# Two issuing queues by batch, TensorE's own second parts, and a re-ordered start and end in an attention and feed-forward kernel

## The chip, the cores and the metric

One core of one Trainium2 chip runs the whole program in one launch. The metric is the device time of an execution in microseconds; the figure for a kernel is the median of its runs. A profiled execution is one more run, of which the trace shows every instruction.

## What is computed

The inputs are x and a context, each 8 batches of 256 rows and 512 columns. Attention here is a causal convolution: products of pairs of context rows are convolved with a kernel of 512 taps for each of 32 heads, then multiplied with the normalised rows of x and summed. A gated feed-forward layer follows. Cut to what matters:

```python
def _L0_xattn_ref(k, v, q, ssm_kernel, D, head_dim):    # k = v = context, q = layernorm(x)
    kv = jnp.einsum('bhil,bhjl->bijhl', k_, v_)
    y = jnp.fft.irfft(jnp.fft.rfft(kv, n=2 * L) * jnp.fft.rfft(ssm_kernel, n=2 * L), n=2 * L)[..., :L]
    out = y + kv * D[None, None, None, :, None]
    return jnp.einsum('bijhl,bhil->bjhl', out, q_)

def _L0_ffn_ref(h_shard, w_gate_up, w_down):
    gate, up = jnp.split(jnp.einsum('bsh,oh->bso', h_shard, w_gate_up), 2, axis=-1)
    return jnp.einsum('bsi,hi->bsh', jax.nn.silu(gate) * up, w_down)

x = x + _L0_xattn_ref(ctx, ctx, _layernorm(x), ssm_kernel, D, 8)
x = x + _L0_ffn_ref(_layernorm(x), w_gate_up, w_down)
```

## The kernel before

Rows are worked on in 8 steps (n) of 32 rows from every batch, as two blocks (bb) of 128 partitions. A step holds 4 heads. The 32 heads fill slots s = 0 to 31. The feed-forward layer runs as 32 passes p, each over one of 8 groups of 256 inner columns and over two steps at once (512 columns); pass p stands in slot s = p + 9 (LAG is 9). So slots 0 to 8 are attention alone, slots 9 to 31 hold a head and a pass, and after that there are passes alone. `acc` holds x and later the sums, and goes out from there.

A head in slots 0 to 9 goes through `convolve` (line 892): POOL makes the pair products `kv` (`pair_products`, L481 and L483) from the transposed context `cT`; TensorE multiplies four row blocks j = 0 to 3 with 1, 2, 3 and 4 Toeplitz matrices cut from the reversed kernel (L899, from `toep`, loaded from the DRAM copy `kpad`); ScalarE copies each block from PSUM into `ysb` (`evac_y`, L543 to L545); VectorE multiplies with the queries (`products`, L690 to L699) and sums (`reduce`, L712). The blocks alternate between two PSUM banks, so block j waits until ScalarE has emptied block j - 2. Later heads use a cheaper scheme (`convolve_few`), which the change leaves alone. `kv` and `ysb` are double-buffered, and POOL waits for the products two heads back.

All transposes (L863) go through two PSUM banks taken in turn, in an order written out in `t_order`; a transposed block may be written when the block two earlier has been emptied (`t_release`). Context (c), queries (q), attention output (o), hidden rows (h) and weight blocks (w) share them.

Feed-forward operands are carried as two rounded parts, the sum of which is the value: ScalarE rounds the first from PSUM (`round_h`, `round_w`), VectorE subtracts it from PSUM to get the second (`split_h` L763, `split_w` L768). Every product is then three matmuls (`PARTS`). The product of gate and up (L776) is rounded by ScalarE (L602) and its second part comes from POOL (`split_a`, L504). `gate_up` (L960) and `down` (L981) use banks 0 and 1, and 2 and 3.

The order on each engine is the order in which the code is written, slot by slot; there is no scheduler. In slots 5 and 7 the first four weight blocks are prepared. Hidden rows of step n are transposed two slots after its four heads are done, later at the end of the slot (`closing`). SP issues almost all DMAs, each row block in four pieces, one for each batch; a wait in its queue holds all that stands behind it. Before the first head TensorE runs `warm` (L990), transposes of a matrix with itself.

## Time and profile before

| | |
|---|---|
| median of 3 runs | 746.96 us (746.92 to 747.98) |
| profiled execution | 747.16 us, span 745.4 us |
| TensorE matmuls busy | 722.3 us, 97% |
| VectorE busy | 409.1 us, 55% |
| ScalarE busy | 242.6 us, 33% |
| POOL busy | 237.3 us, 32% |
| first feed-forward matmul | at 84.26 us |
| last issue ends | at 743.7 us |

The span runs from the first to the last instruction of the profiled execution; what its time has beyond the span, 1.8 us, lies around the program. Engines work side by side, so only time in which the engine that sets the end waits can be won. Times in the timeline are counted from the span's start.

### The profile page before, as it was taken

Reading aid. Unit: us, or ns where it says so; the run is one execution under the profiler, and the core shown is the slowest. Engines: PE = TensorE matmul, PEld = TensorE weight load, DVE = VectorE, ACT = ScalarE, POOL = GpSimd, SP = SyncE. Lnnn points to the kernel's source line nnn. Section 1 sums busy time; section 2 is a strip of 40 time slices with the busy share of each in tenths; the row PEclk is TensorE's granted clock in tenths of the full one; section 3 lists DMA queues with packets and bytes.
Section 4 is the critical chain, followed back from the end, with each engine's and each line's share of the span. In section 5 each row is a group of like instructions: output and inputs, shape, how many; then the busy total and the mean of one; then the engine's idle time right before and its main releaser. Section 6 shows DMA issues by size and latency. Waiting matters only on the chain.

```text
span 745.4 us, 9223 instructions
## 1 busy us (share of the span) xinstructions
PE 722.3 (97%) x3342; PEld 590.0 (79%) x3342; DVE 409.1 (55%) x517; ACT 242.6 (33%) x687; POOL 237.3 (32%) x198
## 2 busy tenths in 40 slices
PE   8996999999999999999999999999999999999996
PEld 7674788878888878888888888888888888888884
DVE  3879687675675644747455564756544532222222
ACT  3555544444344332333233232332332111111110
POOL 3424243422442424442344233532441111211210
PEclk9999999999999999999999999999999999999999
DMA  4342676675756956754555555645544455455522
GB/s 148 107 128 68 204 276 224 199 262 209 247 183 208 307 206 225 231 181 135 192 193 187 205 194 156 230 137 170 194 180 169 170 198 197 173 213 219 224 76 56
DMA packets 55053, 139.43 MB, mean 187 GB/s; under 512 B 7552, under 2 KB 27008, under 8 KB 46816
## 3 DMA queue, kind: packets, MB, share of 16 engines
q1 hardware_dynamic: 50304, 113.60, 45.4%
q10 hardware_dynamic: 4704, 25.23, 8.8%
q8 instruction: 27, 0.44, 0.2%
q14 instruction: 18, 0.15, 0.1%
HBM read 109.25 MB, written 29.56 MB: 186 GB/s over the span
## 4 chain that ended last, share of the span: by engine, by line
PE 87%; DVE 4%; issue 3%; SPq 2%; ACT 2%; DMA 1%; POOL 1%; POOLq 0%; DVEq 0%; ACTq 0%
PE ps L960 46%; PE ps L981 22%; PE ps L911 11%; PE ps L863 5%; PE ps L899 3%; DMA toep<-kpad 1%; DVE oT L712 1%; DVE xn L741 1%; DVE prod L690 0%; DVE prod L694 0%; SPq L422 0%; SPq L359 0%; SPq L349 0%; SPq L415 0%; DVE acc L785 0%
## 5 line engine op out<-in xcount | busy, mean ns | idle before, releaser
L960 PE MATMUL ps<-hT_hi,gu_hi 128*128 128x512 f32 x512 | 213.3, 417 | 0.0
L504 POOL TENSOR_TENSOR a_lo<-a_full,a_hi 128x512 fp32r<-128x512 f32 x64 | 82.8, 1293 | 373.8 <-ACT a_hi L602 373.8
L960 PE MATMUL ps<-hT_hi,gu_lo 128*128 128x512 f32 x512 | 200.5, 392 | 0.0
L960 PE MATMUL ps<-hT_lo,gu_hi 128*128 128x512 f32 x512 | 199.8, 390 | 0.0
L785 DVE TENSOR_TENSOR acc<-ps,acc 128x512 f32<-128x512 f32 x128 | 88.0, 688 | 102.9 <-PE ps L981 102.9
L776 DVE TENSOR_TENSOR a_full<-ps,a_full 128x512 f32<-128x512 f32 x64 | 44.2, 691 | 164.3 <-PE ps L960 164.3
L960 PEld LDWEIGHTS ps<-hT_hi,gu_lo 128*128 128x128 f32 x512 | 96.1, 188 | 20.8
L960 PEld LDWEIGHTS ps<-hT_lo,gu_hi 128*128 128x128 f32 x512 | 96.3, 188 | 20.4
L960 PEld LDWEIGHTS ps<-hT_hi,gu_hi 128*128 128x128 f32 x512 | 96.2, 188 | 20.4 <-DVE hT_lo L763 0.2
L981 PE MATMUL ps<-d_hi,a_hi 128*128 128x512 f32 x256 | 105.1, 411 | 1.4 <-POOL a_lo L504 1.4
L543 ACT ACTIVATE ysb<-ps 128x256 f32<-128x256 f32 x128 | 49.8, 389 | 158.0 <-PE ps L911 126.3
L981 PE MATMUL ps<-d_hi,a_lo 128*128 128x512 f32 x256 | 100.0, 390 | 0.0
L981 PE MATMUL ps<-d_lo,a_hi 128*128 128x512 f32 x256 | 99.6, 389 | 0.0
L602 ACT ACTIVATE a_hi<-a_full 128x512 fp32r<-128x512 f32 x64 | 40.7, 636 | 147.1 <-DVE a_full L776 147.1
L595 ACT ACTIVATE a_full<-ps 128x512 f32<-128x512 f32 x64 | 38.3, 598 | 144.5 <-PE ps L960 144.5
L481 POOL TENSOR_TENSOR kv<-cT 128x1024 f32<-128x1024 f32 x32 | 60.7, 1897 | 42.0 <-DVE prod L699 33.0
L712 DVE TENSOR_REDUCE oT<-prod 128x256 f32<-128x2048 f32 x32 | 72.9, 2278 | 0.2
L911 PE MATMUL ps<-kv,toep 128*128 128x288 f32 x220 | 67.7, 405 | 0.0
L690 DVE TENSOR_TENSOR prod<-ysb,qT 128x1024 f32<-128x1024 f32 x32 | 47.0, 1470 | 33.2 <-ACT ysb L545 33.2
L981 PEld LDWEIGHTS ps<-d_hi,a_hi 128*128 128x128 f32 x256 | 48.1, 188 | 11.9 <-POOL a_lo L504 1.8
L981 PEld LDWEIGHTS ps<-d_hi,a_lo 128*128 128x128 f32 x256 | 48.1, 188 | 10.2
L981 PEld LDWEIGHTS ps<-d_lo,a_hi 128*128 128x128 f32 x256 | 48.1, 188 | 10.0
(61 smaller groups left out, 754.6 us busy)
## 6 DMA issues: line engine op xcount, KB each, us to landing
gu_hi<-gu_parts SPq DMA_DIRECT2D x24, 1024.0 KB, 6.5
gu_lo<-gu_parts SPq DMA_DIRECT2D x24, 1024.0 KB, 8.9
d_hi<-d_parts SPq DMA_DIRECT2D x24, 512.0 KB, 3.5
d_lo<-d_parts SPq DMA_DIRECT2D x24, 512.0 KB, 4.5
wnat<-in_L_ffn_w_gate_up SPq DMA_DIRECT2D x32, 256.0 KB, 3.4
gu_parts<-gu_hi ACTq DMA_DIRECT2D x8, 1024.0 KB, 3.9
gu_parts<-gu_lo ACTq DMA_DIRECT2D x8, 1024.0 KB, 6.8
toep<-kpad SPq DMA_DIRECT2D x22, 192.0 KB, 2.9
```

Of the source, the lines that this page charges most:

```text
L481: nc.gpsimd.tensor_tensor(od, _pattern(c, [(step_a, JB), (0, DIAG), (1, HD)]), _pattern(c, [(step_a, JB), (1, DIAG), (1, HD)]), ALU.mult)
L504: nc.gpsimd.tensor_tensor(lo, a_full[:, c, 0:columns(p)], hi.bitcast(F32), ALU.subtract).then_inc(a_split, 1)
L543: nc.scalar.activation(od[:, :, :, 0:HD], yd, ACT.Copy)
L595: nc.scalar.activation(a_full[:, c, 0:columns(p)], ps[:, GATE_BANK, 0:columns(p)], ACT.Silu).then_inc(silu_done, 1)
L602: nc.scalar.activation(a_part[p % 2][0][:, c * TILE:c * TILE + columns(p)], a_full[:, c, 0:columns(p)], ACT.Copy).then_inc(a_hi, 1)
L690: nc.vector.tensor_tensor(_pattern(prod[:, :], [(sp, JB), (st, DIAG), (2, HD)]), _pattern(y, [(YW, JB), (QW, DIAG), (1, HD)]), _pattern(q, ...
L712: nc.vector.tensor_reduce(o, p, AX_XY, ALU.add).then_inc(reduced, 1)
L776: nc.vector.tensor_tensor(a, ps[:, UP_BANK, 0:columns(p)], a, ALU.mult).then_inc(product_done, 1)
L785: nc.vector.tensor_tensor(to, ps[:, D_BANK + i % 2, :], to, ALU.add).then_inc(added, 1)
L911: return nc.tensor.matmul(ps[:, Y_BANK + bank, 0:w], t_block, x_block, start=start, stop=stop, skip_group_check=True)
L960: ins = nc.tensor.matmul(ps[:, UP_BANK if up else GATE_BANK, 0:columns(p)], w_gu[w % 2][a][:, at:at + P], hT_cols(b, steps[0], 0, columns( ...
L981: ins = nc.tensor.matmul(ps[:, D_BANK + i % 2, :], a_part[p % 2][a][:, c * TILE + q * P:c * TILE + (q + 1) * P], w_d[w % 2][b][:, c * 512: ...
```

## The change

The edits, in the order of the program:

- Start. x of step 0 is loaded for the first row block by ScalarE's queue, for the second by SP's, three quarters ahead of the first Toeplitz load; that load is cut in two halves, of which the first two row blocks need one (`toep_near`). x of step 1 is loaded before the other half of the kernel's differences, and the first weight blocks after head 2's Toeplitz load.
- The pair products of head 0 move from POOL to VectorE (`multiply_pairs`); row deviations of step 1 move there too; POOL's products for head 1 wait until the queries of step 0 are normalised.
- `warm` becomes ordinary f32 matmuls on zeros, 8 + 2 + 5 in place of 10 + 28 transposes.
- The four row blocks of a head in slots 0 to 9 get four banks: two of their own and the two of `down`.
- In slots 0 to 8 the second part of a weight or hidden block is made by TensorE: the transposes of a block count as one accumulation, then a matmul with minus the identity adds minus the first part in the same bank, and ScalarE copies what is left (`take_second`). This is for the four weight blocks of slots 5 and 7 and the two hidden blocks of step 0, whose transposes now stand between the head's row blocks in slot 6.
- In slots 12 and 16 (`closing_behind`) the hidden transposes stand behind the last gate-up block in place of ahead of it, on ScalarE and VectorE accordingly.
- End. `down_last` does the last pass with the first chunk of all four row blocks, then the second, in four banks. The last two steps are stored by SP for the first batches and by ScalarE's queue for the others.

The core of the diff (definitions of `seconds`, `hidden_between` and the copies of the same order on ScalarE are left out):

```diff
+        def y_bank(g, j):
+            return (Y_BANK, Y_BANK + 1, D_BANK, D_BANK + 1)[j]
+        def d_bank(p, i):
+            return D_BANK + (i % 2 if p < len(PASSES) - 1 else i - blocks_to[p])
...
+        def closing_behind(s):
+            return closing(s) if s - LAG < GROUPS else None
...
             sp.wait_ge(kp_ready, 2)
             sp.dma_start(kpad[:, 0:KROW], kp[:, 0:KROW]).then_inc(kpad_written, 16)
+            for b in range(BLOCK_BATCHES - 1):
+                load_first_x(1, b)
             sp.wait_ge(kpad_written, 16)
-            load_toep(0)
-            for bb in range(BB):
-                for b in range(BLOCK_BATCHES):
-                    sp.dma_start(batch_of(acc_of(0, bb), b), batch_rows(x, 0, bb, b)).then_inc(x_loaded[bb], 16)
+            sp.dma_start(toep[0][:, 2 * P:L], toeplitz(0, 2 * P, 2 * P)).then_inc(toep_near, 16)
+            load_first_x(1, BLOCK_BATCHES - 1)
+            sp.dma_start(toep[0][:, 0:2 * P], toeplitz(0, 0, 2 * P)).then_inc(toep_loaded[0], 16)
             load_toep(1)
+            load_x(1)
...
+            for n in (STEPS - 2, STEPS - 1):
+                sp.wait_ge(added, blocks_to[-1] - BB * (STEPS - 1 - n) - 1)
+                for b in range(BLOCK_BATCHES):
+                    sp.dma_start(batch_rows(out, n, 0, b), batch_of(acc_of(n, 0), b)).then_inc(stored, 16)
...
             def pair_products(g):
                 n, k = divmod(g, STEP_HEADS)
+                if g == 1:
+                    pool.wait_ge(q_normed, BB)
...
+            for b in range(BLOCK_BATCHES):
+                act.dma_start(batch_of(acc_of(0, 0), b), batch_rows(x, 0, 0, b)).then_inc(x_loaded[0], 16)
...
+            for n in (STEPS - 2, STEPS - 1):
+                act.wait_ge(added, blocks_to[-1] - BB * (STEPS - 1 - n))
+                for b in range(BLOCK_BATCHES):
+                    act.dma_start(batch_rows(out, n, 1, b), batch_of(acc_of(n, 1), b)).then_inc(stored, 16)
...
+            nc.vector.memset(oT[:, 0:P], 0.0).then_inc(nothing, 1)
...
+            dve.wait_ge(c_evac, BB)
+            multiply_pairs(nc.vector, 0)
             query_deviation(0)
             normalise_query(0)
+            dve.wait_ge(q_normed, BB)
+            query_deviation(1)
...
-                if closing(s) is not None:
-                    split_h(closing(s))
+                if closing_ahead(s) is not None:
+                    split_h(closing_ahead(s))
                 if p is not None:
                     multiply(p, 1)
+                if closing_behind(s) is not None:
+                    split_h(closing_behind(s))
...
+            def second_part(key):
+                if key[0] == "h":
+                    pe.wait_ge(h_hi, key[1] * BB + key[2] + 1)
+                    first = hT_of(0, *key[1:])
+                else:
+                    pe.wait_ge(w_hi, w_at[key[1:]] + 1)
+                    first = w_part(*key[1:], 0)
+                nc.tensor.matmul(ps[:, t_bank(*key), :], minus[:, :], first, start=False, stop=True,
+                                 skip_group_check=True).then_inc(second_ready, 1)
...
-                wait(pe, y_evac, y_at[g] + j - 1)
+                wait(pe, y_evac, y_at[g] + j + 1 - LB)
...
-                    nc.tensor.transpose(ps[:, GATE_BANK, 0:P], ident[:, :], ident[:, :])
+                    nc.tensor.matmul(ps[:, GATE_BANK, 0:P], oT[:, 0:P], oT[:, 0:P], start=True, stop=True)
+            def down_last(p):
+                w, i = PASSES[p][0], blocks_to[p]
+                pe.wait_ge(d_loaded[w % 2], 32 * ((w - GROUPS) // 2 + 1))
+                pe.wait_ge(y_evac, y_at[H])
+                for c in range(CHUNKS):
+                    pe.wait_ge(a_split, CHUNKS * p + c + 1)
+                    for q in range(BB * TILE_STEPS):
+                        if c == 0 and q < 2:
+                            pe.wait_ge(added, i + q - 1)
...
+            pe.wait_ge(nothing, 1)
+            warm(8)
             pe.wait_ge(ident_ready, 4)
-            warm(10)
             transpose_c(0)
-            warm(28)
+            warm(5)
+            pe.wait_ge(minus_ready, 1)
...
+                        if j == 1:
+                            for key in seconds(s):
+                                second_part(key)
+                        if j == 2 and hidden_between(s) is not None:
+                            transpose_h(hidden_between(s))
+                        if j == 3 and hidden_between(s) is not None:
+                            for bb in range(BB):
+                                second_part(("h", hidden_between(s), bb))
```

TensorE at the start of the program (`ident,cnat` are context transposes, `kv,toep` Toeplitz products), before:

```order
L990 MATMUL ps<-ident 128x128 x10
L863 MATMUL ps<-ident,cnat 128x128 x8
L990 MATMUL ps<-ident 128x128 x28
L899 MATMUL ps<-kv,toep 128x288 x6
L863 MATMUL ps<-ident,xn 128x128 x8
L899 MATMUL ps<-kv,toep 128x288 x24
```

and with the change:

```order
L1097 MATMUL ps<-oT 128x128 x8
L954 MATMUL ps<-ident,cnat 128x128 x4
L1097 MATMUL ps<-oT 128x128 x2
L954 MATMUL ps<-ident,cnat 128x128 x4
L1097 MATMUL ps<-oT 128x128 x5
L1006 MATMUL ps<-kv,toep 128x288 x6
L954 MATMUL ps<-ident,xn 128x128 x8
```

The warm-ups are fewer and of another kind, and stand ahead of, between and behind the two groups of transposes; what follows keeps its place.

TensorE in slots 5 to 7 (`wnat` are weight blocks, `xn` hidden rows or queries), before:

```order
L863 MATMUL ps<-ident,wnat 128x128 x8
L899 MATMUL ps<-kv,toep 128x288 x10
L863 MATMUL ps<-ident,cnat 128x128 x8
L863 MATMUL ps<-ident,xn 128x128 x8
L899 MATMUL ps<-kv,toep 128x288 x10
```

and with the change:

```order
L954 MATMUL ps<-ident,wnat 128x128 x8
L1006 MATMUL ps<-kv,toep 128x288 x3
L965 MATMUL ps<-gu_hi,minus 128x512 x2
L1006 MATMUL ps<-kv,toep 128x288 x3
L954 MATMUL ps<-ident,xn 128x128 x8
L1006 MATMUL ps<-kv,toep 128x288 x4
L965 MATMUL ps<-hT_hi,minus 128x512 x2
L954 MATMUL ps<-ident,cnat 128x128 x8
L1006 MATMUL ps<-kv,toep 128x288 x10
```

Head 6 is cut after its second and third row block; the hidden rows come ahead of the context, and four matmuls with minus the identity are new (two more stand in slot 8).

VectorE in slot 16 (`d_lo` are second parts of a down block, `hT_lo` of hidden rows), before:

```order
L768 TENSOR_TENSOR d_lo<-ps,d_hi 128x512 x2
L763 TENSOR_TENSOR hT_lo<-ps,hT_hi 128x4x128 x2
L776 TENSOR_TENSOR a_full<-ps,a_full 128x512
L712 TENSOR_REDUCE oT<-prod 128x32x8
L785 TENSOR_TENSOR acc<-ps,acc 128x512
```

and with the change:

```order
L848 TENSOR_TENSOR d_lo<-ps,d_hi 128x512 x2
L856 TENSOR_TENSOR a_full<-ps,a_full 128x512
L843 TENSOR_TENSOR hT_lo<-ps,hT_hi 128x4x128 x2
L792 TENSOR_REDUCE oT<-prod 128x32x8
L865 TENSOR_TENSOR acc<-ps,acc 128x512
```

The splits of the hidden rows change places with the product that follows the gate-up block.

## Rows read from the trace of the kernel before

**Rows 1.** The page, part 1: busy time, share, instructions of each engine.
```profile
PE 722.3 (97%) x3342; PEld 590.0 (79%) x3342; DVE 409.1 (55%) x517; ACT 242.6 (33%) x687; POOL 237.3 (32%) x198
```
**Rows 2.** Windows: length, then busy PE, PEld, DVE, ACT, POOL; clock, DMA share, GB/s.
```profile
11.80:84.26 72.46, 62.10 (x290) 45.64 (x288) 58.56 (x79) 39.65 (x145) 25.29 (x23) 1.00 0.35 110
```
**Rows 3.** Timeline of the start: start us, us, engine, line, operation, out<-in, [idle before].
```profile
6.75 5.26 PE L990 MATMUL ps<-ident 128*128 128x128 f32 x28
...
7.49 0.38 ACT L563 ACTIVATE cT<-ps 128x256 f32<-128x256 f32 x1
...
9.80 0.45 POOL L483 TENSOR_TENSOR kv<-cT 128x128 f32<-128x128 f32 x1
...
11.85 3.16 PE L899 MATMUL ps<-kv,toep 128*128 128x288 f32 x12
...
13.73 2.70 DVE L731 TENSOR_SCALAR xn<-acc,meanvar,rstd 128x512 f32<-128x512 f32 x2 [0.90 <-POOL rstd L498]
...
36.27 0.99 DVE L731 TENSOR_SCALAR xn<-acc,meanvar,rstd 128x512 f32<-128x512 f32 x2
```
**Rows 4.** Line 990 in two windows: duration ns min/median/max, first and last start.
```profile
L990 PEld LDWEIGHTS ps<-ident x12: 230/230/230, 6.5 to 8.9; 128*128 128x128 f32 x12
...
L990 PEld LDWEIGHTS ps<-ident x8: 140/140/195, 10.8 to 11.6; 128*128 128x128 f32 x8
```
**Rows 5.** DMA landings up to 30 us: the Toeplitz loads, then the kernel's rows.
```profile
DMA to landing us min/median/max: 3.2/3.2/4.7
...
kpad<-prod SPq DMA_DIRECT2D x1, 80.0 KB, 1.8
```
**Rows 6.** Timeline, heads 4 and 5.
```profile
40.45 3.66 PE L899 MATMUL ps<-kv,toep 128*128 128x288 f32 x14 [1.00 <-ACT ysb L545]
...
43.94 1.04 PE L863 MATMUL ps<-flip,oT 128*128 128x128 f32 x8
...
44.63 0.20 ACT L545 ACTIVATE ysb<-ps 128x32 f32<-128x32 f32 x1
...
44.82 5.10 PE L899 MATMUL ps<-kv,toep 128*128 128x288 f32 x20
...
44.97 1.23 DVE L690 TENSOR_TENSOR prod<-ysb,qT 128x1024 f32<-128x1024 f32 x1 [2.27 <-ACT ysb L545]
...
46.98 0.42 DVE L699 TENSOR_TENSOR prod<-ysb,qT 128x256 f32<-128x256 f32 x1
...
47.54 1.89 POOL L481 TENSOR_TENSOR kv<-cT 128x1024 f32<-128x1024 f32 x1 [4.72 <-DVE prod L699]
...
49.40 0.46 POOL L483 TENSOR_TENSOR kv<-cT 128x128 f32<-128x128 f32 x1
```
**Rows 7.** Waits from 11.8 to 84.3 us: us in total, times, longest.
```profile
PE ps L863 <- DVE xn L731: 2.5, 2, 1.6
...
PE ps L863 <- ACT qT L572: 1.2, 2, 0.9
```
**Rows 8.** TensorE's waits from 84 to 732 us; then timeline at slot 12, page groups.
```profile
PE ps L863 <- DVE d_lo L768: 2.9, 2, 1.5
...
167.70 1.20 ACT L579 ACTIVATE hT_hi<-ps 128x512 fp32r<-128x512 f32 x2 [1.43 <-PE ps L863]
...
168.34 1.29 DVE L763 TENSOR_TENSOR hT_lo<-ps,hT_hi 128x512 fp32r<-128x512 f32 x2 [0.84 <-ACT hT_hi L579]
...
L776 DVE TENSOR_TENSOR a_full<-ps,a_full 128x512 f32<-128x512 f32 x64 | 44.2, 691 | 164.3 <-PE ps L960 164.3
L602 ACT ACTIVATE a_hi<-a_full 128x512 fp32r<-128x512 f32 x64 | 40.7, 636 | 147.1 <-DVE a_full L776 147.1
```
**Rows 9.** Timeline of the end; a window there, columns as above; landing of the stores.
```profile
733.86 0.50 PE L981 MATMUL ps<-d_hi,a_hi 128*128 128x512 f32 x1 [1.43 <-POOL a_lo L504]
...
736.27 7.41 SPq L411 DMA_DIRECT2D out<-acc  x16
...
739.20 0.39 PE L981 MATMUL ps<-d_hi,a_lo 128*128 128x512 f32 x1
...
739.63 0.69 DVE L785 TENSOR_TENSOR acc<-ps,acc 128x512 f32<-128x512 f32 x1 [0.67 <-PE ps L981]
...
740.00:742.00 2.00, 0.00 (x0) 0.00 (x0) 0.32 (x1) 0.00 (x0) 0.00 (x0) 1.00 0.58 148
...
out<-acc SPq DMA_DIRECT2D x16, 64.0 KB, 1.7
```

More of the change, by code:

```diff
@@ L141, in xattn_ffn @@
         x_loaded = [sem(f"x_loaded{i}") for i in range(BB)]
+        toep_near = sem("toep_near")
+        nothing = sem("nothing")
         toep_loaded = [sem(f"toep_loaded{i}") for i in range(2)]
@@ L174, in xattn_ffn @@
         w_split = sem("w_split")
+        minus_ready = sem("minus_ready")
+        second_ready = sem("second_ready")
         gate_ready = sem("gate_ready")
@@ L260, in averaged @@
             n = s // STEP_HEADS + 1
-            return n if n < STEPS and s % STEP_HEADS == (1 if n < ACC_STEPS else 2) else None
+            return n if 1 < n < STEPS and s % STEP_HEADS == (1 if n < ACC_STEPS else 2) else None
         def few(g):
@@ L290, in prepared, with seconds, hidden_between @@
             return [(u, 2 * CHUNKS + e) for e in range(2)] if 0 <= u < GROUPS else []
+        def seconds(s):
+            return [("w",) + gu for gu in prepared(s - 1, 2)] if s < LAG else []
+        def hidden_between(s):
+            return hidden_of(s) if s < LAG else None
         w_order = [gu for s in range(SLOTS) for place in range(3) for gu in prepared(s, place)]
@@ L298, in xattn_ffn @@
             late = pass_of(s - 1) is None
+            if hidden_of(s) is not None:
+                t_order += [("h", hidden_of(s), bb) for bb in range(BB)]
             if context_of(s) is not None and late:
                 t_order += [("c", context_of(s), bb) for bb in range(BB)]
-            if hidden_of(s) is not None:
-                t_order += [("h", hidden_of(s), bb) for bb in range(BB)]
             t_order += [("w",) + gu for gu in prepared(s, 0)]
@@ L314, in xattn_ffn @@
         t_at = {key: i for i, key in enumerate(t_order)}
+        second_order = []
+        for s in range(LAG):
+            second_order += seconds(s)
+            if hidden_between(s) is not None:
+                second_order += [("h", hidden_between(s), bb) for bb in range(BB)]
+        second_at = {key: i for i, key in enumerate(second_order)}
         def t_bank(*key):
@@ L430, in _ @@
                     load_rows(s // STEP_HEADS + 1)
-                if s == 0:
-                    for i in range(WNAT):
-                        load_natural(i)
                 if pass_of(s) is not None and first_of[PASSES[p][0]] == p:
@@ L442, in _ @@
                     load_toep(s + 2)
+                if s == 0:
+                    for i in range(WNAT):
+                        load_natural(i)
                 for place in (1, 2):
@@ L449, in _ @@
                 for n in range(STEPS):
-                    second = n % TILE_STEPS if end[n] < len(PASSES) - 1 else 0
-                    if end[n] == p - 1 - second:
+                    second = n % TILE_STEPS
+                    if end[n] == p - 1 - second and end[n] < len(PASSES) - 1:
                         store_step(n)
@@ L635, in _ @@
                     evac_y(g, LB - 1)
+                if hidden_of(s) is not None and s == LAG:
+                    round_h(hidden_of(s))
                 if context_of(s) is not None and late:
                     evac_c(context_of(s))
-                if hidden_of(s) is not None and late:
-                    round_h(hidden_of(s))
                 if closing_row(s):
@@ L806, in _ @@
                 g, p, last = head_of(s), pass_of(s), pass_of(s - 1)
-                if hidden_of(s) is not None:
+                if hidden_of(s) is not None and s >= LAG:
                     split_h(hidden_of(s))
@@ L1006, in _ @@
                         convolve(g, j)
+                        if j == 1:
+                            for key in seconds(s):
+                                second_part(key)
+                        if j == 2 and hidden_between(s) is not None:
+                            transpose_h(hidden_between(s))
+                        if j == 3 and hidden_between(s) is not None:
+                            for bb in range(BB):
+                                second_part(("h", hidden_between(s), bb))
                 if s == 0:
@@ L1009, in _ @@
                     convolve(g, LB - 1)
+                if hidden_of(s) is not None and s == LAG:
+                    transpose_h(hidden_of(s))
                 if context_of(s) is not None and late:
                     transpose_c(context_of(s))
-                if hidden_of(s) is not None and late:
-                    transpose_h(hidden_of(s))
                 if s == LAG:
```

85 lines of the change are left out of this document (62 added, 23 removed).

## The prediction

> **What bounds the kernel now.** I read part 1 of the page first: TensorE is busy 97% of the span [rows 1], so a gain has to be sought where TensorE is *not* fed. The waits of TensorE from the first feed-forward matmul (84 us) to the last (732 us) are one line, two waits of 2.9 us together [rows 8]; everything else there is back to back. So three places are left: the stretch before 84.26 us, these two waits, and the end.
>
> In the first stretch the view of the windows shows TensorE busy 62.10 of 72.46 us [rows 2], but a record's tail counts as busy even when nothing follows, so I count by steps. In an unbroken piece of a head, 14 records start between 40.45 and 43.94 us, 0.249 us each, and eight transposes take from 43.94 to 44.82 us, 0.110 us each [rows 6]. The stretch from 11.85 us has 200 Toeplitz records (two for each matmul of this type) and 88 transposes: 49.8 + 9.7 = 59.5 us of work in 84.26 - 11.85 = 72.4 us. The other 12.9 us are waits: for normalised rows, for ScalarE to empty a bank, for VectorE's part splits in front of them in its queue (two of the lines: [rows 7]). VectorE, busy 58.56 us here [rows 2], is the engine that most of them end on. At the end, TensorE stops 1.43 us for POOL's split of the last product [rows 9], and sixteen stores leave one queue one after the other for 7.41 us.
>
> **The change, part by part.**
>
> *The start, -2.15 us.* Before, the first Toeplitz product starts at 11.85 us, because 28 warm-up transposes run from 6.75 for 5.26 us; the pair products were ready at 9.80 + 0.45 = 10.25 us [rows 3]. Now VectorE makes them. It waits for ScalarE's last copy, which ended at 7.49 + 0.38 = 7.9 us. Fifteen ordinary f32 matmuls replace the 38 warm-ups; they start about a microsecond earlier, but each has two records. Eight of them at the pace of the slow weight loads, 0.230 us [rows 4], last 3.7 us, and the second group of context transposes may then stand up to 0.5 us later than before, or earlier by as much if the clock is up by then. So the copy ends between 7.4 and 8.4 us. The pair product on VectorE has no row; the nearest are its product of 1,024 elements, 1.23 us (44.97), and of 256, 0.42 us (46.98) [rows 6], sum 1.65; POOL's 2.3 us is the other end. I take 1.65, the same engine and size: ready at 9.7 us (9.1 to 10.7). The first halved Toeplitz load is no later: kernel rows landed in 1.8 us, about 6.2 us, and 256 KB took 3.2 us [rows 5], so half of that lands by 9.4 us.
>
> The clock bears on this. The weight loads of the old warm-ups change from 230 to 140 ns between 8.9 and 10.8 us [rows 4]; I read the first as the 1.2 GHz level, the second as 2.4. Only transposes had run until then. The Trainium skill ("TensorE: Matmul & The Clock Gate", Part 4: PE-mode transpose) says that full clock does not engage for transposes, which this trace contradicts. By that rule the new ordinary matmuls would lift the clock where the old could not, and the start would be 9.1 us and the sum 733.4 us; by the row they need not be better, and I keep 9.7.
>
> *Between 9.7 us and the first feed-forward matmul, -6.3 us.* Added: six second-part matmuls (four weight blocks, two row blocks). Nearest are the 24 matmuls of the same shape from 733.86 to 739.20 us, 0.232 us a step [rows 9]; 6 x 0.232 = 1.4 us of TensorE work, not hidden (2.3 us at a record's full 0.39). ScalarE takes six copies of 0.6 us (two row copies lasted 1.20 [rows 8]), 3.6 us on top of its 39.65 [rows 2], and VectorE loses six subtractions (two last 1.29 [rows 8]), 3.9 us. Row deviations of step 1 also move into VectorE's idle start, and the first normalisation, 2.70 us beside POOL's pair products, falls ahead of them since POOL now waits; alone it takes 0.99 us (36.27) [rows 3], so query transposes come near 13 us. That wait delays head 1's pairs to 13.1 + 2.3 = 15.4 us; head 0's last block ends near 15.7 us, so it is covered. In SP's queue x of step 1 now waits for x of step 0 to land; of what stands behind it, head 2's Toeplitz load is due only when head 0 ends, and landing takes 3.2 us [rows 5], to 18.9, before 20.7 when it is used.
>
> What is late next, worked as chains: (a) head 2's pairs. After a head's last record: copies to 44.63 + 0.20, 0.7 us from the record's end; three products on VectorE, 44.97 to 47.40, 2.43; POOL 47.54 to 49.86, 2.32 [rows 6]; with hand-overs 5.8 us against the 20 x 0.249 = 5.0 us of the head between: 0.8. (b) In head 6 the context transposes wait for ScalarE to take the row blocks' second parts: 0.23 + 2 x 0.6 - some overlap, 1.0. (c) The third step's normalised queries still stand behind VectorE's reduction; up to 1.6 now [rows 7], 1.5 kept. (d) The weight transposes behind them wait for ScalarE as now, 1.2, 1.4 with sequencing. (e) 0.5 for the rest. Sum 5.2, against 12.9: the two-bank waits on ScalarE go with four banks, and the splits no longer hold VectorE. So -7.7 + 1.4 = -6.3 us; feed-forward starts at 84.26 - 2.15 - 6.3 = 75.8 us. Unpriced ends: all waits gone gives 70.6, all kept 83.5 (-2.15 + 1.4).
>
> *Slots 12 and 16, -2.2 us.* The hidden transposes stand behind a gate-up block instead of waiting for VectorE's split of the last down block; both waits, 2.9 us [rows 8], go. In slot 12 the result is needed five passes later, free. In slot 16 it is needed at once: after gate-up ends, product 0.69, rounding 0.64, two row copies 1.20 and the last split 0.69 later make 3.4 us with hand-overs [rows 8], while TensorE has 0.9 us of transposes, 6 x 0.232 of down and 0.5 of a Toeplitz product, 2.8. A new wait of 0.7 us (0 to 1.5).
>
> *The end, -2.6 us.* With the first chunk of all four row blocks ahead of the second, twelve matmuls, 2.8 us, cover the wait of 1.43 us. TensorE ends that much earlier (a third of a microsecond at most is lost to VectorE's add for the second block). The last stores then need the add (0.69 [rows 9]) and, on two queues, eight issues each: 8 x 0.463 = 3.7 us from about 737.4 on the old time axis on ScalarE's queue, last landing 1.7 after its issue [rows 9]: 742.4 to 742.8 instead of 745.4. The DMA engines were 58% busy with one queue [rows 9], so two would ask for a little over all of them; that is why I take 2.6 and not 3.0.
>
> The Trainium skill ("DMA: Bandwidth & Descriptors", Issuing engines are not separate DMA queues) says that all issuers end on the same 16 engines and that two save only sequencer time, usually small. By it the stores would gain nothing and the sum would be 737.0; here issuing took 7.41 of the last 9.1 us, with the engines a little over half used.
>
> *Nothing elsewhere.* The Y blocks in the down banks come before any down product needs them; the moved x and weight loads land with microseconds to spare; the -1 diagonal is ready (ScalarE, about 5 us) before TensorE asks.
>
> Sum: 2.15 + 6.3 + 2.2 + 2.6 = 13.2 us. The profiled execution took 747.16 us (span 745.4), which gives 734.0; the median of the runs, 746.96, is 0.2 lower, inside what I round.
>
> **The rivals.**
>
> 1. *The waits stay.* If ScalarE, with 3.6 us more, becomes what VectorE was, the 12.9 us stay, only renamed: 734.0 + 7.7 = 741.7 us. For it: (b) is such a wait. Against: ScalarE would hold 43 us of work in 66.
>
> 2. *The stores do not overlap.* If sixteen stores still take 7.4 us from the first add (near 736.7 instead of 736.27), the end gains nothing: with 2.6 back and 0.4 on top, 737.0 us. Against: 58% [rows 9]; for it: one stretch near two thirds would be enough to lose half the gain. The Trainium skill's rule on the shared engines, above, is its page.
>
> 3. *Slower: the low clock lasts.* Before, the warm-ups filled 6.75 to 12 us without a gap [rows 3]; now 15 warm-ups leave perhaps 1.5 us idle before it. If the low level then holds into the heads, a head's 20 records take up to 10 us instead of 5.0, a loss of half of each microsecond. Against the gain of 13.2 it decides from 26 us of heads at the low level, up to about 36 us in the span: then over 747. Against: the clock rose at 10 to 11 us with gaps and transposes alone, and the heads run almost without breaks. A delay of some 3 us beyond 11 costs 1.5 us and stays in my range.
>
> 4. *The change does nothing where it says.* If head 0 is not the start of a chain but the first normalisation is, the start gains nothing: 736.2 us, inside the range.
>
> **How the numbers follow.** Forecast 0.71; waits stay 0.07; no overlap of the stores 0.09; no gain at the start 0.04; low clock 0.03; waits nearly all gone (about 730) 0.03; something unnamed that eats all 0.03. The forecast's own spread: start +0.9 and -0.6, waits +2.3 and -2.5, slot 16 +-0.7, end +-0.5, so about 731.5 to 737. Up to 738.5 takes in the stores' case and a clock that is a little late. About 0.2% (1.5 us) is what a measurement can tell from no change. Faster by more than that 0.94, within it 0.03, slower 0.03.
>
> **What would show it.** First Toeplitz record at 9 to 10.5 us; first gate-up near 76; in slots 12 and 16 no wait for VectorE's split, but one for the row split ahead of pass 8; no TensorE gap over 0.5 us at the end; stores from two queues ending about 4 us after the last add. I am wrong in the mechanism if gate-up starts after 80 us, or if weight loads at 230 ns show after 13 us.

## The result and the profile after

The changed kernel takes 733.51 us, the median of 4 runs (733.41 to 735.38), beside 747.39 us for the kernel before, measured with it (746.92 to 747.98): a ratio of 0.982, interval 0.9802 to 0.9838. The forecast was 734.0 us. The profiled execution took 733.6 us, its span is 731.8 us; by place it is compared with the span of before, 745.4 us, so 13.6 us are to be placed.

Part 1 of the page and the chain that ended last, with the kernel of after:

```profile
PE 718.6 (98%) x3340; PEld 590.0 (81%) x3340; DVE 405.6 (55%) x514; ACT 245.1 (33%) x694; POOL 234.6 (32%) x196
...
PE 94%; SPq 2%; DVE 2%; DMA 1%; ACT 1%; issue 0%; DVEq 0%; ACTq 0%
```

TensorE's busy time fell by only 3.7 us [rows 1]; most of what went is time in which it waited. TensorE in the timeline from the first Toeplitz record to the first feed-forward matmul:

```profile
9.91 3.15 PE L1006 MATMUL ps<-kv,toep 128*128 128x288 f32 x12 [1.62 <-DMA toep<-kpad]
12.89 1.04 PE L954 MATMUL ps<-ident,xn 128*128 128x128 f32 x8
...
21.72 5.09 PE L1006 MATMUL ps<-kv,toep 128*128 128x288 f32 x20 [0.99 <-DMA toep<-kpad]
...
32.90 1.11 PE L954 MATMUL ps<-ident,xn 128*128 128x128 f32 x8 [0.37 <-DVE xn L811]
...
46.55 0.84 PE L965 MATMUL ps<-gu_hi,minus 128*128 128x512 f32 x2
...
53.02 1.12 PE L954 MATMUL ps<-ident,cnat 128*128 128x128 f32 x8 [0.90 <-ACT hT_lo L662]
...
60.43 1.11 PE L954 MATMUL ps<-ident,xn 128*128 128x128 f32 x8 [1.43 <-DVE xn L811]
62.41 0.63 PE L954 MATMUL ps<-ident,wnat 128*128 128x128 f32 x4 [0.87 <-ACT qT L625]
63.39 0.63 PE L954 MATMUL ps<-ident,wnat 128*128 128x128 f32 x4 [0.35 <-ACT qT L625]
...
75.71 0.50 PE L1067 MATMUL ps<-hT_hi,gu_hi 128*128 128x512 f32 x1
```

Against [rows 3] the first Toeplitz record comes 1.94 us earlier, at 9.91, and from there to the first feed-forward matmul it is 65.8 us instead of 72.4. Every wait that the profile still lists stands in brackets; the releaser that it names at 21.72 us is the wrong one (see the run with the weight loads moved). From 76 us to the last pass one wait is left (view of the waits, columns as in [rows 7]), against two of 2.9 us in [rows 8]:

```profile
PE ps L1067 <- DVE hT_lo L843: 0.5, 1, 0.5
```

The end in the timeline (VectorE's adds, the two store queues), and a window with the columns of [rows 2]:

```profile
724.86 2.73 DVE L865 TENSOR_TENSOR acc<-ps,acc 128x512 f32<-128x512 f32 x4 [3.11 <-PE ps L1110]
...
725.58 3.60 SPq L512 DMA_DIRECT2D out<-acc  x8
...
726.27 3.68 ACTq L755 DMA_DIRECT2D out<-acc  x8
...
727.00:729.00 2.00, 0.00 (x0) 0.00 (x0) 0.59 (x1) 0.00 (x0) 0.00 (x0) 1.00 0.91 259
```

Sixteen issues of 7.41 us on one queue [rows 9] became eight and eight, 3.60 and 3.68 us, side by side. By place: start 1.94, up to the feed-forward 6.6, from there to the first record of the last pass 2.86 (645.15 us from 75.71 to 720.86, before 648.01 from 84.26), end 2.19 (10.94 us, before 13.13). The sum is 13.6 us.

### The profile page after: what moved, and what is told of

It reads as the page before. It is cut to its first block, busy times and chain, and to the rows that moved or that the text cites. A ratio compares the mean times of both kernels' runs of the same rounds, so it can differ in the third digit from the quotient of the medians.

```text
span 731.8 us, 9225 instructions
## 1 busy us (share of the span) xinstructions
PE 718.6 (98%) x3340; PEld 590.0 (81%) x3340; DVE 405.6 (55%) x514; ACT 245.1 (33%) x694; POOL 234.6 (32%) x196
## 4 chain that ended last, share of the span: by engine, by line
PE 94%; SPq 2%; DVE 2%; DMA 1%; ACT 1%; issue 0%; DVEq 0%; ACTq 0%
PE ps L1067 48%; PE ps L1088 23%; PE ps L1018 12%; PE ps L954 6%; PE ps L1006 5%; DMA toep<-kpad 1%; DVE acc L865 0%; SPq L405 0%; SPq L395 0%; SPq L466 0%; PE ps L1110 0%; DMA kpad<-prod 0%; DVE oT L792 0%; DVE prod L770 0%; DVE hT_lo L843 0%
## 5 line engine op out<-in xcount | busy, mean ns | idle before, releaser
L1088 PE MATMUL ps<-d_hi,a_hi 128*128 128x512 f32 x248 | 102.1, 412 | 0.0
L1088 PE MATMUL ps<-d_hi,a_lo 128*128 128x512 f32 x248 | 96.9, 391 | 0.0
L1088 PE MATMUL ps<-d_lo,a_hi 128*128 128x512 f32 x248 | 96.5, 389 | 0.0
L245 POOL TENSOR_TENSOR kv<-cT 128x1024 f32<-128x1024 f32 x31 | 58.7, 1895 | 32.3 <-DVE prod L779 31.2
L1088 PEld LDWEIGHTS ps<-d_hi,a_lo 128*128 128x128 f32 x248 | 46.6, 188 | 9.9
L1088 PEld LDWEIGHTS ps<-d_lo,a_hi 128*128 128x128 f32 x248 | 46.6, 188 | 9.7
L1088 PEld LDWEIGHTS ps<-d_hi,a_hi 128*128 128x128 f32 x248 | 46.6, 188 | 9.7
```

What stands on the lines that cost most here:

```text
L245: eng.tensor_tensor(od, _pattern(c, [(step_a, JB), (0, DIAG), (1, HD)]), _pattern(c, [(step_a, JB), (1, DIAG), (1, HD)]), ALU.mult)
L1088: ins = nc.tensor.matmul(ps[:, D_BANK + i % 2, :], a_part[p % 2][a][:, c * TILE + q * P:c * TILE + (q + 1) * P], w_d[w % 2][b][:, c * 512: ...
```

## The experiments

All are made from the changed kernel; "later" and "more" are against its 733.51 us, and first feed-forward matmuls against its 75.71 us. The kernel before, run beside them on three chips, took 747.48, 747.78 or 747.92 us, where it took 747.39 beside the changed kernel; so a difference of half a microsecond between two of these medians need not come from the edit.

### Second parts by VectorE again

```diff
-                            for key in seconds(s):
-                                second_part(key)
...
-                                second_part(("h", hidden_between(s), bb))
...
-                if hidden_of(s) is not None and s >= LAG:
+                if hidden_of(s) is not None:
                     split_h(hidden_of(s))
...
-                if s >= LAG:
-                    for e in prepared(s, 2):
-                        split_w(*e)
+                for e in prepared(s, 2):
+                    split_w(*e)
```

> The changed kernel with the six second parts of slots 5 to 8 made by VectorE again, at the same places of the order; the four banks and the new order of the hidden rows stay. Theory (VectorE's queue is what the splits hold up): the six matmuls with minus the identity go (-1.4 us of TensorE work), but VectorE has some 3.9 us more, most of it ahead of work that TensorE waits for; the first gate-up comes 1 to 3 us later than 75.71 and the time is 734.5 to 736.5 us. Rival (the gain before the feed-forward came from the banks and the order alone): no later, 732 to 734 us.

Measured: 736.79 us (736.55 to 737.66), 3.3 more. Waits of TensorE before the feed-forward:

```profile
PE ps L947 <- DVE gu_lo L842: 3.7, 1, 3.7
...
PE ps L947 <- DVE hT_lo L837: 1.8, 1, 1.8
```

The first feed-forward matmul starts at 78.59 us, 2.9 later, although six matmuls are gone. So the matmul with minus the identity is worth its 1.4 us of TensorE: it takes work out of the queue on which the rest waits. The loss is a little over the upper end. On VectorE the first split starts only at 51.08 us, behind the normalisation of the hidden rows and the products of a head; the second starts at 56.07, behind a reduction of 2.27 us and the row statistics.

### Two banks for a head's row blocks

```diff
-            return (Y_BANK, Y_BANK + 1, D_BANK, D_BANK + 1)[j]
+            return Y_BANK + j % 2
...
-                wait(pe, y_evac, y_at[g] + j + 1 - LB)
+                wait(pe, y_evac, y_at[g] + j - 1)
```

> The changed kernel with the four row blocks of a head alternating between two banks again. Theory: the waits of TensorE for ScalarE's copies of the blocks come back, 2.2 us in the kernel before and more in the heads where ScalarE now also takes second parts: first gate-up 2 to 4 us later, 735.5 to 737.5 us. Rival (the chain of products and pairs of the next head sets the pace anyway, and a wait inside the head only replaces one at its start): 733.3 to 734.3 us.

Measured: 735.89 us (735.88 to 737.42), 2.4 more; first feed-forward matmul at 78.0 us.

```profile
PE ps L1006 <- ACT ysb L598: 2.6, 5, 1.0
...
PE ps L954 <- DVE xn L811: 0.6, 1, 0.6
```

The waits for ScalarE's copies are back, 2.6 us. A part of the rival is true: the wait for normalised queries fell from 1.8 to 0.6, which fits a later TensorE that finds VectorE further on. The sum still grew.

### Hidden transposes ahead of the gate-up block

```diff
 def closing_behind(s):
-            return closing(s) if s - LAG < GROUPS else None
+            return None
 def closing_ahead(s):
-            return closing(s) if s - LAG >= GROUPS else None
+            return closing(s)
```

> The changed kernel with the hidden transposes of slots 12 and 16 ahead of the last gate-up block again. Theory: two waits for VectorE's split of the down block return, 2.9 us, and the wait of 0.5 us ahead of pass 8 goes: 735.7 to 736.3 us. Rival (the split's delay is then taken up by the slot behind it): 733.3 to 734 us.

Measured: 736.89 us (736.19 to 738.22), 3.4 more and over the theory's range; two of the four runs, 736.19 and 736.20, lie in it. The two old waits are back and the new one is gone:

```profile
PE ps L954 <- DVE d_lo L848: 2.9, 2, 1.5
```

From the first feed-forward matmul to the last pass it is 647.96 us again (77.55 to 725.51), as in the kernel before (648.01), against 645.15 in the changed kernel.

The profiled execution is the longest run, 738.22 us, and 1.6 us of it belong to something else: TensorE's clock fell in head 0. Windows of it (columns as in [rows 2]):

```profile
8.00:10.00 2.00, 0.04 (x1) 0.00 (x0) 1.89 (x3) 0.00 (x0) 0.00 (x0) 1.00 0.77 205
10.00:12.00 2.00, 1.94 (x7) 1.56 (x8) 1.08 (x4) 0.69 (x3) 0.56 (x1) 0.84 0.84 252
12.00:14.00 2.00, 2.00 (x5) 1.43 (x5) 1.78 (x4) 0.70 (x3) 0.88 (x2) 0.50 0.67 165
```

TensorE was idle for 2.03 us before 10.06, and the granted clock then was at its lower level, 0.50, from 12 to 14 us; the first twelve records took 4.81 us instead of 3.15. In the profile of the changed kernel the same idle time is 1.62 us and the clock stays at 1.00; in the run with POOL's pairs (below) it is 2.32 us, and the clock stays at 1.00 there too. So the length of this stop alone does not decide it. One of the changed kernel's four runs took 735.38 us at a mean clock of 0.997, the others 733.4 to 733.6 us at 0.999 and 1.0. That run has no trace, and the mean takes in the end as well, where the clock of the changed kernel's profile is 0.50 from 730 to 732 us with TensorE done; that it had such a fall is not shown.

### Warm-ups later, and of the other kind

Two runs, the second with both edits:

```diff
-            warm(8)
             pe.wait_ge(ident_ready, 4)
+            warm(6)
```
```diff
-                    nc.tensor.matmul(ps[:, GATE_BANK, 0:P], oT[:, 0:P], oT[:, 0:P], start=True, stop=True)
+                    for _ in range(2):
+                        nc.tensor.transpose(ps[:, GATE_BANK, 0:P], ident[:, :], ident[:, :])
```

> The changed kernel with its first warm-ups (ordinary f32 matmuls) fewer, six in place of eight, and started only when the identity is there, as the transposes of the kernel before were (1.9 us instead of 1.05). It is the partner of the next run, which differs in the kind of warm-up alone. Theory (the clock rises some microseconds after TensorE's first unbroken work, of whatever kind): weight loads reach 140 to 190 ns between 6 and 8 us, first Toeplitz record within 0.4 us of 9.91, time 733 to 734.5 us. Rival (the early start is what lifts the clock): loads at 230 ns or more until after 9 us, first Toeplitz 0.5 us later or more.

> As the run before it, but each ordinary warm-up matmul (two records) is replaced by two transposes of the identity: same start, same count of records, another kind. Theory (from the weight loads of the kernel before, which went from 230 to 140 ns while only transposes had run): the clock rises within a microsecond of where it does with ordinary warm-ups, and the time is within 0.7 us of that run. Rival (the Trainium skill's rule that full clock does not engage for transposes): the loads stay at 230 ns until ordinary Toeplitz matmuls have run, so past 10 us, the first head's records are slow, and the time is 1 to 3 us longer than with ordinary warm-ups.

Measured: 733.59 us (733.56 to 733.88) with ordinary warm-ups, 733.7 us (733.31 to 734.8) with transposes. Weight loads of the warm-ups in two windows, first with ordinary matmuls, then (a second fence) with transposes:

```profile
L1097 PEld LDWEIGHTS ps<-oT x12: 285/333/333, 2.0 to 4.3; 128*128 128x128 f32 x12
...
L1097 PEld LDWEIGHTS ps<-oT x14: 190/192/337, 5.3 to 7.7; 128*128 128x128 f32 x14
```
```profile
L1098 PEld LDWEIGHTS ps<-ident x12: 182/230/230, 2.0 to 4.2; 128*128 128x128 f32 x12
...
L1098 PEld LDWEIGHTS ps<-ident x14: 140/141/230, 5.2 to 7.5; 128*128 128x128 f32 x14
```

Either kind begins with slow loads (333 and 230 ns) and has fast ones for most of 5.2 to 7.7 us (192 and 141 ns). The column of the granted clock does not show this: in all these profiles it reads 1.00 from the start, also over slow loads. The kernel before in the stretch of the 230 ns of [rows 4] (length, busy PE, clock, DMA share, GB/s):

```profile
6.00:8.00 2.00, 2.00 (x10) 1.00 0.24 70
```

So the level has to be read from loads at a place where the column does move. In the run with POOL's pairs, the granted clock is 0.50 from 64 to 66 us, and the loads of transposes take

```profile
L950 PEld LDWEIGHTS ps<-ident,wnat x8: 183/226/231, 64.1 to 65.6; 128*128 128x128 f32 x8
```

against 141 ns for the same blocks in the changed kernel, at 1.00. Loads of ordinary f32 matmuls, the Toeplitz products of the run above, took 337 ns from 12 to 14 us, at 0.50, and 190 ns from 17 to 20 us, at 1.00. By these lengths both kinds begin at the lower level and reach the upper one in the same place. The kind makes no difference that these runs show; against the Trainium skill ("TensorE: Matmul & The Clock Gate", Part 4: PE-mode transpose), full clock did engage with transposes alone. In the kernel before, where the loads were still at 230 ns at 8.9 us [rows 4], TensorE had also begun at 1.92 us, but its weight loads stopped for 1.08 us before 5.84, waiting for the second context block:

```profile
5.84 0.71 PEld L863 LDWEIGHTS ps<-ident,cnat 128*128 128x128 f32 x4 [1.08 <-DMA cnat<-in_ctx]
```

With the change two warm-ups stand in that place, and loads were fast before the stop that is left (0.30 to 0.34 us, ending at 6.2 to 6.5 us). The changed kernel begins at 1.05 us and still has loads of 303 to 337 ns up to 5.9 us, so its earlier start did not bring the rise forward. That it was work in the place of the stop, and not work of another kind, fits all four traces; a run with nothing but that stop changed was not made.

### All last stores on one queue

```diff
-                sp.wait_ge(added, blocks_to[-1] - BB * (STEPS - 1 - n) - 1)
-                for b in range(BLOCK_BATCHES):
+                for bb in range(BB):
+                    sp.wait_ge(added, blocks_to[-1] - BB * (STEPS - 1 - n) - 1 + bb)
+                    for b in range(BLOCK_BATCHES):
...
-            for n in (STEPS - 2, STEPS - 1):
-                act.wait_ge(added, blocks_to[-1] - BB * (STEPS - 1 - n))
```

> The changed kernel with all sixteen last stores issued by SP in the order of the row blocks; the last pass stays as changed. Theory (one queue issues a 64 KB store in 0.46 us, sixteen in 7.4 us, whatever the DMA engines could take): issues from 725.6 to 733.0 us, last landing 1.7 us later, span end near 734.7 and time near 736.5 us, some 3 us more than with two queues. Rival (the rule that issuers share the engines and a second one saves little): under 1 us more, 734.5 us or less.

Measured: 736.53 us (736.24 to 737.73), 3.0 more, as expected.

```profile
725.90 7.40 SPq L513 DMA_DIRECT2D out<-acc  x16
...
729.00:731.00 2.00, 0.00 (x0) 0.00 (x0) 0.00 (x0) 0.00 (x0) 0.00 (x0) 0.86 0.53 137
```

One queue keeps the engines 0.53 busy at 137 GB/s, two 0.91 at 259 GB/s. The Trainium skill ("DMA: Bandwidth & Descriptors", Issuing engines are not separate DMA queues) calls the sequencer time that a second issuer saves usually small. For these 16 stores of 64 KB at the end of the kernel it was not: issuing set the end.

### The last pass block by block

```diff
-            return D_BANK + (i % 2 if p < len(PASSES) - 1 else i - blocks_to[p])
+            return D_BANK + i % 2
...
-                if s == SLOTS:
-                    down_last(last)
-                    continue
```

> The changed kernel with the last pass block by block in two banks again, as in the kernel before; its stores leave from two queues as changed. Theory (the first chunk of all blocks covers the wait for POOL's split): TensorE waits 1.2 to 1.5 us for that split again and ends as much later, but the adds of the blocks are then spread and the stores start earlier against the last add, so that the time rises by only 0.3 to 1.3 us, 733.8 to 734.8 us. Rival (adds that come spread are worth more than the wait, as the run with the end by block, 732.43 us, might suggest): 733 us or less.

Measured: 734.42 us (734.17 to 735.23), 0.9 more, within the theory. TensorE waits 1.4 us for POOL's split again, the adds come 1.36 us apart, and the last issue of a store ends 1.8 us after the last add, in place of 2.4:

```profile
PE ps L1088 <- POOL a_lo L558: 1.4, 1, 1.4
...
729.16 0.69 DVE L865 TENSOR_TENSOR acc<-ps,acc 128x512 f32<-128x512 f32 x1 [0.67 <-PE ps L1088]
...
727.17 4.52 ACTq L755 DMA_DIRECT2D out<-acc  x8
```

The profiled execution, 735.23 us, has a fall of the clock in it, at another place:

```profile
58.00:60.00 2.00, 0.90 (x4) 0.38 (x2) 2.00 (x2) 0.69 (x3) 1.93 (x2) 1.00 0.05 6
60.00:62.00 2.00, 1.11 (x8) 0.83 (x8) 2.00 (x4) 0.92 (x2) 0.00 (x0) 0.98 0.44 125
62.00:64.00 2.00, 1.69 (x8) 1.46 (x9) 1.97 (x3) 1.71 (x4) 0.79 (x1) 0.50 0.00 0
```

Here TensorE waits for queries and for ScalarE's copies of them, and stands half idle for 4 us; the same stretch of the changed kernel stayed at 1.00. The feed-forward starts 0.9 us later in this execution.

### Head 0's pairs on POOL again

```diff
-            dve.wait_ge(c_evac, BB)
-            multiply_pairs(nc.vector, 0)
...
+            pair_products(0)
...
-                if g == 1:
-                    pool.wait_ge(q_normed, BB)
```

> The changed kernel with head 0's pair products on POOL again, ahead of everything else there as in the kernel before, and without POOL's wait for the queries; warm-ups, loads and the rest as changed. Theory (with VectorE's pairs ready at 9.54 us the halved Toeplitz load, landing at 9.9 us, was the last to come; POOL's 2.3 us would take its place): first Toeplitz record at 10.3 to 10.6 us, and the first normalisation slows to 2 us or more beside POOL, so that the fourth row block of head 0 waits: first gate-up 0.5 to 1.5 us later, 734 to 735 us. Rival (the load bounds the start whoever makes the pairs, and the chain that follows is set by the first normalisation): first Toeplitz within 0.2 us of 9.91 and the time within 0.3 us of 733.5.

Measured: 736.98 us (736.37 to 737.41), 3.5 more, over twice what the theory allowed. Timeline of the start:

```profile
10.00 0.45 POOL L247 TENSOR_TENSOR kv<-cT 128x128 f32<-128x128 f32 x1
...
10.60 3.15 PE L1002 MATMUL ps<-kv,toep 128*128 128x288 f32 x12 [2.32 <-POOL kv L247]
...
12.25 2.70 DVE L809 TENSOR_SCALAR xn<-acc,meanvar,rstd 128x512 f32<-128x512 f32 x2 [0.90 <-POOL rstd L549]
...
14.41 1.25 PE L950 MATMUL ps<-ident,xn 128*128 128x128 f32 x8 [0.67 <-DVE xn L809]
```

The first Toeplitz record is at 10.60 as expected, and the normalisation beside POOL is at 2.70 us again. Together they cost 1.7 us, and head 2 starts at 23.44 against 21.72. Another microsecond is lost from 64 to 68 us, where this profile shows the clock at 0.50 and then 0.70, as in the run before:

```profile
64.00:66.00 2.00, 1.86 (x9) 1.64 (x10) 1.97 (x3) 1.57 (x3) 0.96 (x1) 0.50 0.00 0
66.00:68.00 2.00, 2.00 (x8) 1.54 (x7) 1.21 (x1) 1.29 (x4) 1.34 (x2) 0.70 0.60 157
```

The feed-forward starts at 78.44. None of the four runs has a mean clock over 0.997, so what the edit costs without such a fall was not measured. The theory's two steps were right and sized too small by a few tenths; the clock was no part of it.

### Queries ahead of the reduction, and weight loads later

```diff
+                if context_of(s) is not None and s < LAG:
+                    normalise_query(context_of(s))
                 if multiplied_in(s) is not None:
                     reduce(g)
...
-                if context_of(s) is not None:
+                if context_of(s) is not None and s >= LAG:
                     normalise_query(context_of(s))
```
```diff
-                if s == 0:
+                if s == 1:
                     for i in range(WNAT):
                         load_natural(i)
```

> The changed kernel with the queries of the second and third step normalised ahead of VectorE's reduction in slots 2 and 6, instead of behind it. Theory (TensorE's two waits for normalised queries, 1.8 us, end on a reduction of 2.29 us that nobody else waits for at once): these waits go, the reduction's end moves 1.0 us back under cover of the next head's blocks: first gate-up 1.2 to 1.8 us earlier, 731.7 to 732.3 us. Rival (the products and pairs of the next head, behind the reduction, become the wait): less than 0.5 us, 733 us or more.

> As the run before it, and the four first weight blocks (256 KB each) are loaded one slot later, behind head 3's Toeplitz load. Theory (head 2's Toeplitz load took 5.2 us to land, beside these four that were issued right behind it, and TensorE waits 0.99 us for it): that wait goes or shrinks to 0.2 us, where the pair products of head 2 are ready: 0.5 to 1.0 us less than the run before it. Rival (something else in the slot is late by as much): within 0.3 us of the run before it.

Measured: 733.41 us (733.37 to 733.63) with the first edit, 733.47 us (733.02 to 733.56) with both. The gain is nil, as the rivals' numbers had it, but by a way that I had not named. VectorE and TensorE with the first edit:

```profile
29.95 2.57 DVE L811 TENSOR_SCALAR xn<-acc,meanvar,rstd 128x512 f32<-128x512 f32 x2
32.44 2.27 DVE L792 TENSOR_REDUCE oT<-prod 128x256 f32<-128x2048 f32 x1
...
32.33 1.04 PE L956 MATMUL ps<-ident,xn 128*128 128x128 f32 x8
...
39.55 1.09 PE L956 MATMUL ps<-flip,oT 128*128 128x128 f32 x8 [1.34 <-DVE oT L792]
```

The waits for queries are gone, but ahead of the reduction the two normalisations run beside POOL's pair products (30.16 to 32.83 us) and take 2.57 us; behind it, where POOL ends 0.2 us after they begin, they took 0.99 us. VectorE's next products start 1.4 us later (34.75 us against 33.37), and TensorE waits 1.34 us for the last reduction of the step instead.

With the loads moved as well, TensorE still stops before head 2. POOL's pairs and TensorE:

```profile
20.83 0.46 POOL L247 TENSOR_TENSOR kv<-cT 128x128 f32<-128x128 f32 x1
...
21.39 5.09 PE L1008 MATMUL ps<-kv,toep 128*128 128x288 f32 x20 [1.00 <-issue]
```

The record starts 0.10 us after the pairs end at 21.29. In the changed kernel they end at 21.61 (21.16 + 0.45) and the record starts at 21.72: the same distance, with the Toeplitz load named in brackets. That load had landed before: it was issued at 16.45 us, and of the changed kernel's Toeplitz loads up to 30 us none took longer than 4.5 us (20.95):

```profile
16.45 0.42 SPq L415 DMA_DIRECT2D toep<-kpad  x1
...
DMA to landing us min/median/max: 3.0/3.2/4.5
```

So the pairs set head 2's start there too. The 5.2 us of the expectation are the time from the load's issue to TensorE's record and not to the landing.

### The end by block

```diff
-                for c in range(CHUNKS):
-                    pe.wait_ge(a_split, CHUNKS * p + c + 1)
-                    for q in range(BB * TILE_STEPS):
+                for q, c in ((0, 0), (1, 0), (0, 1), (1, 1), (2, 0), (2, 1), (3, 0), (3, 1)):
+                    if q == 0:
+                        pe.wait_ge(a_split, CHUNKS * p + c + 1)
...
+                for bb in range(BB):
+                    sp.wait_ge(added, blocks_to[-1] - BB * (STEPS - 1 - n) - 1 + bb)
+                    for b in range(0, BLOCK_BATCHES, 2):
...
+                    for b in range(1, BLOCK_BATCHES, 2):
```

> The changed kernel with another end: first chunk of two row blocks, second chunk of these two, then the last two blocks one after the other, so that the four adds come at different times; the stores of every block are halved between the two queues. Theory (at the end the stores queue up behind adds that come all at once, and 16 issues plus the landing set the end): the last issue needs two stores per queue behind the last add instead of eight behind the second, and the span ends 1 to 1.6 us earlier, 732 to 732.6 us. Rival (the DMA engines, 0.91 busy from 727 to 729 us in the changed kernel, set the end): half of that or less, 733 us or more.

> The edits of the run before it together with the end by block and the stores halved between two queues (732.43 us by itself, 1.1 us less than the changed kernel). Theory (the places are far apart on TensorE's path, so that the gains add): 1.0 to 1.2 us less than the run before it, about 730 us. Rival (the gains do not add): within 0.5 us of the better of the two.

Measured: 732.43 us (732.21 to 734.18) with the new end alone, and 732.03 us (731.98 to 732.13) with the two edits above as well, a ratio to before of 0.9783 (0.9764 to 0.9801). The adds and SP's queue with the new end alone:

```profile
723.66 1.38 DVE L867 TENSOR_TENSOR acc<-ps,acc 128x512 f32<-128x512 f32 x2 [1.77 <-PE ps L1112]
725.73 0.69 DVE L867 TENSOR_TENSOR acc<-ps,acc 128x512 f32<-128x512 f32 x1 [0.68 <-PE ps L1112]
727.09 0.69 DVE L867 TENSOR_TENSOR acc<-ps,acc 128x512 f32<-128x512 f32 x1 [0.67 <-PE ps L1112]
...
724.38 4.24 SPq L513 DMA_DIRECT2D out<-acc  x8
```

Two blocks cover POOL's split as well as four did, and adds that come spread let the stores start 1.2 us earlier. The run changes two things, the order of the last pass and the halving of each block's stores, and does not tell what each is worth. The new end gained 1.1 us alone and 1.4 us on top of the two other edits. As these gain nothing by themselves, the last time is also within 0.5 us of the better run, as the rival had it: that gains add is not shown, and the 730 us counted on a gain that did not come. This last version beats both kernels: 1.5 us less than the changed one. Whether the two edits give any of that beside the new end, 0.4 us between runs on two chips, is not shown.

## Why the prediction was right

Point by point, forecast against trace, in us:

| term | forecast | measured |
|---|---|---|
| start | -2.15 | -1.94 |
| up to the feed-forward | -6.3 | -6.6 |
| slots 12 and 16 | -2.2 | -2.86 |
| end | -2.6 | -2.19 |
| sum | -13.2 | -13.6 |

The sum is nearer than its terms: the start and the end gained 0.6 us less than forecast and the two others 1.0 us more, and that these cancel in part is luck.

- **Start.** The size was near, the reason was not. VectorE's pairs were ready at 9.54 us (forecast 9.7), but the halved Toeplitz load, put down as landed by 9.4, came last, at 9.9: the kernel's rows took 2.3 us to land instead of 1.8 [rows 5], with x loads of two queues around them (that these were the reason was not tested), and the Toeplitz load was issued only at 6.75 us. The run with POOL's pairs shows that the move to VectorE was needed all the same, for the start and for the normalisation, which fell from 2.70 to 1.00 us.
- **Up to the feed-forward.** Of the chains, (a) the pairs of head 2 took 1.0 (forecast 0.8), (b) the context behind the second parts 0.9 (1.0), (c) the third step's queries 1.4 (1.5), (d) the weight transposes 1.2 (1.4), (e) the rest 0.4 (0.5). The feed-forward starts at 75.71 (75.8). The runs with VectorE's splits and with two banks show that these two parts of the change were worth 3.3 and 2.4 us. Step (a) is the pairs' although the trace names the Toeplitz load, as shown above; but that load, put down as landed by 18.9, landed only at 20.95, 0.7 us ahead of the pairs.
- **Slots 12 and 16.** No wait in slot 12; in slot 16 one of 0.5 us for the row split ahead of pass 8, in place of 0.7. The listed waits account for 2.4 of the 2.86 us. The other 0.5 us belong to the same move, as the run with the hidden transposes ahead gives the whole stretch back (647.96 us); at which records they lie was not read.
- **End.** TensorE's part is 1.3 us (last record 5.62 us after the pass's first, before 6.93) and not 1.4, as it waited 0.26 us for the second block's add. Eight issues a queue took 3.6 to 3.7 us as worked out. The other 0.3 us of the shortfall lie in where the queues start and in the landing (median 1.9 us on ScalarE's queue instead of 1.7), with the engines 0.91 busy: the reason given for 2.6 in place of 3.0, sized too small.
- **The rivals.** The waits did not stay (first). The stores overlap (second): one queue costs 3.0 us. The low clock did not last (third): where it fell, in three of the variants' profiles, it was for 2 to 4 us at 0.9 to 1.7 us each, of the size that the prediction kept inside its range, and far from the 13.2 us of this rival. The start gained (fourth).

## What to carry to other kernels

Where one engine's queue holds up the matrix engine, give a part of its work to whoever waits for it, the matrix engine itself included: 1.4 us of matmuls bought 3.3 us net. Ask of every move which engine will run beside the moved instruction: here a normalisation took 2.57 us in the one place and 0.99 us in the other, and a wait that had gone came back one step later. Small stores at the end gain from a second queue (3.0 us here), and some more (1.1 us) when their blocks are finished one after the other and each block's stores are halved between the queues.

## What was not expected of the hardware

VectorE's normalisation of two blocks takes 0.99 to 1.00 us alone, or nearly so, and 2.57 to 2.70 us beside POOL's pair products; I had used this for the start and overlooked it when I moved the queries.

TensorE's granted clock fell from 1.0 to 0.50 (1.2 GHz) after 2.03 us of idle time before head 0 in one profile, and after two waits around 60 us in two others. The rows do not show from which point on. At the start the clock stayed at 1.00 after 1.62 us of idle time in the changed kernel's profile, and after 2.32 us in that with POOL's pairs. Around 60 us it fell behind two stretches of 2.00 us with TensorE busy 0.90 and 1.11 us (the last pass block by block) and 0.72 and 1.11 (POOL's pairs), and did not fall behind 0.83 and 1.11 (the hidden transposes ahead) or 1.00 and 1.11 (the changed kernel). So it can fall there, at a price of 0.9 to 1.7 us. The versions with the queries first, in which the long wait before the query transposes is gone, had no run that stood out: the twelve runs of the three lie within 0.6 us of each other kernel by kernel, where the changed kernel's lie within 2.0. The run with ordinary warm-ups later keeps that wait, and its four runs lie within 0.4 us; so that the wait makes the difference is not shown.

The column of the granted clock read 1.00 in the first microseconds of each of the profiles read here, while the weight loads had the lengths that go with 0.50 elsewhere; there the loads tell the level and the column does not.
